# Layer 0 of a two-layer convolution and attention kernel: the keys' convolution as two strips of 64 columns, y summed out of PSUM by VectorE and scaled by GpSimd

## The chip, the cores and the metric

The kernel runs on one core of one Trainium2 chip. The metric is the device time of one execution in microseconds; several executions are timed and their median is given. The profile is one further execution, recorded by the hardware profiler.

## What is computed

The input x is 8 frames of 128 channels and 96 x 96 positions. Layer 0 attends, at each position, from each of the 8 frames to 17 neighbouring positions in all 8 frames (136 keys), and adds a branch from an rgb image. Layer 1 is a second, different attention and is not touched. Cut to what matters (F = 8 frames, T = 17 taps, I = 64 inner channels, P = 9216 positions):

```python
g  = neighborhoods(conv1x1(x, g_w, g_b))          # values, (P, F*T, I)
th = neighborhoods(conv1x1(x, theta_w, theta_b))  # keys, (P, I, F*T)
ph = conv1x1(x, phi_w, phi_b)                     # queries, (P, F, I)
attn = softmax(einsum('pfc,pck->pfk', ph, th))
y = einsum('pfk,pkc->pfc', attn, g)
f_r = relu(a[:, None, :] + b[:, :, None]) / T     # rgb branch, weights from rgb's keys and x's queries
y_r = einsum('pft,pti->pfi', f_r, g_r)
return conv1x1(y, W_w, W_b) + conv1x1(y_r, rgb_W_w, rgb_W_b) + x
```

## The kernel before

A first stage makes the rgb fields, then `layer0` runs, then layer 1. `layer0` is written with a program for each engine and explicit semaphores. It goes over 96 image rows r, and in each over six tiles ct of 16 columns x 8 frames = 128 queries; n = 6r + ct numbers the tiles. A tile's queries are four strips of 32, and each strip sees 336 candidate keys (three far rows of 80, two near rows of 48, and masks remove what is no tap). The order of work is the order of the program on each engine:

- TensorE, for tile n: `scores(n)` into s_ps (L461, f32, four strips of 32 columns, 240 and 96 keys), `values(n-3)` into y_ps (L477, with p_t and p_t_low; L481, the rgb part), `turn_tile(n-2)`, the transposes of the probabilities' high and low halves (L547, L554), then `job_y` and `job_x`, the extra jobs of this tile. `job_y`: y of the image row before is turned (L488) in ct 0 (its first three tiles) and ct 3 (its last three), and the output convolution (L493) is in ct 1 and ct 4. `job_x`: the keys' convolution of image row r+4 (L405, `conv_th`), half the frames in ct 1 and half in ct 2; the queries' convolution of image row r+1 (L424) in ct 3 and ct 4; the values' convolution (L411) in ct 5.
- VectorE, for tile n: `mask_scores(n)` (L752, which gives neg_s and its minimum, and L755), `divide(n-3)` (L767, L770, L774), `take_t(n-2)`, which copies the turned low half to p_t_low (L760), then what this ct adds: g_sum (L727) in ct 0, the output row z (L783) in ct 1 and 5, a half of th (L712) in ct 2 and 3, g_parts' third part (L736) in ct 2, a half of q_all (L718) in ct 3 and 4.
- ScalarE, for tile n: `exp(n)` (L666), f_relu (L660), the copy of the turned high half to p_t (L671), then y_t (L676) in ct 0 and 3, g_parts' other parts in ct 1 and 2, b_all (L631) in ct 3 and 4.
- GpSimd, for tile n: `low_parts(n)`, which makes probs_low (L834), `rgb_weights(n)`, which makes f_rgb (L829), and g_rest (L840) in ct 0.
- SP issues all DMAs: rows of x, windows of values and of rgb's fields, and the stores.

y_ps holds four blocks of 64 columns: three parts of y, not yet divided by the softmax's sum, and the rgb part. `divide` inverts the sum into a small table `factor` (its fourth entry is 1), multiplies all four blocks by it into y_sb, and adds the first three up in SBUF. The keys' convolution has the theta weights twice, in columns 0 to 63 and 64 to 127 of `w_th`, and only output partitions 0 to 63 are read:

```python
pe.matmul(bank[:, 0:HALF], w_th[:, :], x_rows[:, t % XR, h * HF:(h + 1) * HF, :], ...)   # L405
dve.tensor_scalar(th[0:CI, ...], bank[0:CI, 0:HALF]..., B_TH[0:CI], None, ALU.add)       # L712
```

mc_ps, mb_ps and ma_ps are the banks that these convolutions share.

## Time and profile before

| | us |
|---|---|
| median of 3 runs (5163.98 to 5167.58) | 5165.66 |
| the profiled execution | 5170.42 |
| its span, first to last instruction | 5168.6 |
| TensorE matmul busy in the span | 4951.7 (96%) |
| VectorE busy | 4028.7 (78%) |
| ScalarE busy | 3273.4 (63%) |
| GpSimd busy | 3514.4 (68%) |
| mean granted TensorE clock | 0.987 of full speed |

Busy time is the union of an engine's instructions, with matmul ends modelled; it says how full an engine is, not what it waits for. In the timeline a row is a run of like instructions: its start, the time from the first's start to the last's end, engine, line, what is written from what, and in brackets how long the engine sat idle before it and who ended that. PE is TensorE's matmuls, PEld its weight loads, DVE VectorE, ACT ScalarE, POOL GpSimd. An idle that ended with "issue" waited for nothing that the profile shows.

### The profile page before, as it was taken

What the parts mean: (1) busy time and instruction counts of PE and PEld (TensorE: products, weight loads), DVE (VectorE), ACT (ScalarE), POOL (GpSimd) and SP (SyncE); (2) the same over time, 40 slices, a digit from 0 to 9 for tenths busy, and PEclk for the clock granted to TensorE, in tenths of its full rate; (3) what the DMA queues carried; (4) which work ended last, traced back from release to release, by engine and by line L of the source; (5) the groups of instructions that cost most, each with busy time, mean ns of one, the idle gap of its engine ahead of it and who ended that gap; (6) DMA issues with size and microseconds to landing.
All of it is one profiled execution on the core that took longest, in us unless ns stands there. A gap on an engine that the chain in (4) does not pass through costs nothing.

```text
span 5168.6 us, 192271 instructions
## 1 busy us (share of the span) xinstructions
PE 4951.7 (96%) x81042; PEld 3331.6 (64%) x81760; DVE 4028.7 (78%) x8157; ACT 3273.4 (63%) x6635; POOL 3514.4 (68%) x3850
## 2 busy tenths in 40 slices
PE   5999999999999978999999999999999999999999
PEld 4777777777777745666666666666666666666665
DVE  3888888888888877777777777777777778777775
ACT  1666666667666745666666666666666666666666
POOL 1444444444444435888888888888888888888888
PEclk8999999999999989999999999999999999999999
DMA  8666666666666631001001001001001000100000
GB/s 156 131 132 134 133 133 135 133 132 135 135 134 134 134 83 43 14 14 49 14 14 51 14 12 51 14 14 51 14 12 50 14 14 15 48 14 14 14 14 16
DMA packets 619263, 331.94 MB, mean 64 GB/s; under 512 B 583867, under 2 KB 585321, under 8 KB 614121
## 3 DMA queue, kind: packets, MB, share of 16 engines
q1 hardware_dynamic: 618409, 319.60, 26.4%
q8 instruction: 652, 10.68, 0.9%
q14 instruction: 202, 1.65, 0.1%
HBM read 211.25 MB, written 108.28 MB: 62 GB/s over the span
## 4 chain that ended last, share of the span: by engine, by line
PE 53%; DVE 6%; issue 4%; POOL 0%; ACT 0%; DVEq 0%; POOLq 0%; ACTq 0%
PE o_ps L1146 18%; PE st_ps L1133 13%; PE mx_ps L1104 7%; PE st_ps L1131 7%; DVE part_max L1390 4%; PE mx_ps L1112 2%; PE m_ps L1092 2%; PE m_ps L1127 1%; PE m_ps L1160 1%; PE m_ps L1154 1%; PE m_ps L1161 1%; POOL probs_low L1075 0%; DVE v_f L1431 0%; PE mx_ps L1118 0%; DVE v_max L1436 0%
## 5 line engine op out<-in xcount | busy, mean ns | idle before, releaser
L1075 POOL TENSOR_TENSOR probs_low<-probs 128x512 f16<-128x512 f32 x2592 | 2652.6, 1046 | 608.9 <-ACT probs L1293 595.0
L1293 ACT ACTIVATE probs<-st_ps 128x512 f32<-128x512 f32 x2592 | 1498.0, 596 | 994.5 <-PE st_ps L1133 983.0
L1390 DVE TENSOR_REDUCE part_max<-mx_ps 128x2 f32<-128x1024 f32 (+1 forms) x1440 | 1542.5, 1114 | 281.6 <-PE mx_ps L1104 269.9
L1146 PEld LDWEIGHTS o_ps<-v_t,probs 128*128 128x128 bf16 x20736 | 1104.3, 98 | 674.8 <-issue 438.6
L1133 PE MATMUL st_ps<-q_hl,k_hi 128*128 128x512 f32 x2592 | 1498.8, 584 | 3.4 <-DVE q_mx L1401 3.4
L1146 PE MATMUL o_ps<-v_t,probs 128*128 128x65 f16 (+1 forms) x20736 | 1384.4, 196 | 1.9 <-POOL probs_low L1075 1.8
L834 POOL TENSOR_TENSOR probs_low<-probs 128x336 f16<-128x336 f32 x576 | 430.4, 747 | 914.3 <-ACT probs L666 914.2
L1146 PE MATMUL o_ps<-v_t,probs_low 128*128 128x65 f16 x10368 | 1049.8, 193 | 0.0
L1146 PEld LDWEIGHTS o_ps<-v_t,probs_low 128*128 128x128 f16 x10368 | 817.4, 99 | 0.0
L1131 PE MATMUL st_ps<-q_mx,k_lo 128*128 128x512 bf16 x1874 | 715.4, 382 | 0.2 <-ACT probs L1293 0.2
L666 ACT ACTIVATE probs<-neg_s,lifted 128x336 f32<-128x336 f32 x576 | 331.4, 575 | 515.2 <-DVE lifted L755 504.1
L1104 PE MATMUL mx_ps<-k_hi,q_hl 64*128 64x512 f32 (+1 forms) x2880 | 537.1, 435 | 45.7 <-DVE part_max L1390 15.9
L1133 PEld LDWEIGHTS st_ps<-q_hl,k_hi 128*128 128x128 f32 x2592 | 497.8, 192 | 3.2
L461 PE MATMUL s_ps<-th,q_all 128*32 128x240 f32 (+1 forms) x9216 | 454.9, 314 | 2.3 <-issue 2.2
L1104 PEld LDWEIGHTS mx_ps<-k_hi,q_hl 64*128 64x128 f32 x2880 | 227.9, 186 | 344.0 <-issue 211.5
L461 PEld LDWEIGHTS s_ps<-th,q_all 128*32 128x32 f32 x9216 | 242.8, 109 | 320.4 <-issue 229.6
L752 DVE CUSTOM_DVE_ANT_0 neg_s<-s_ps,mask 128x336 f32<-128x336 f32 x576 | 288.6, 501 | 140.8 <-PE s_ps L461 140.4
L1131 PEld LDWEIGHTS st_ps<-q_mx,k_lo 128*128 128x128 bf16 x2592 | 250.9, 97 | 143.6 <-ACT probs L1293 133.3
L671 ACT COPY p_t<-t_high_ps 96x512 bf16<-96x512 bf16 x576 | 327.8, 569 | 23.0 <-PE t_high_ps L547 18.2
L477 PE MATMUL y_ps<-g_far,p_t 80*32 80x192 bf16 x6912 | 317.7, 247 | 16.3 <-ACT p_t L671 5.6
L829 POOL TENSOR_TENSOR f_rgb<-f_relu,rgb_mask 110x128 f32<-110x128 f32 x576 | 333.1, 578 | 0.0
L477 PE MATMUL y_ps<-g_far,p_t_low 80*32 80x128 bf16 x6912 | 299.7, 219 | 5.7 <-issue 5.6
(160 smaller groups left out, 7763.0 us busy)
## 6 DMA issues: line engine op xcount, KB each, us to landing
g_far<-layer_g SPq DMA_DIRECT2D x96, 720.0 KB, 5.6
g_near<-layer_g SPq DMA_DIRECT2D x96, 432.0 KB, 4.9
x_rows<-in_x_dram SPq DMA_DIRECT2D x96, 384.0 KB, 3.8
layer_out<-z_row SPq DMA_DIRECT2D x96, 384.0 KB, 4.7
x_sb<-layer_out SPq DMA_DIRECT2D x32, 1152.0 KB, 9.3
out_dram<-res SPq DMA_DIRECT2D x144, 256.0 KB, 2.0
layer_g<-g_parts SPq DMA_DIRECT2D x96, 288.0 KB, 3.4
gr_win<-rgb_fields_padded SPq DMA_DIRECT2D x480, 33.5 KB
```

Source lines behind the costliest of these rows:

```text
L461: mm = pe.matmul(s_ps[j * STRIP:(j + 1) * STRIP, ct % 2, at:end], q_all[:, r % R2, c0:c0 + STRIP_COLS, :].rearrange("p c f -> p (c f)"), t ...
L477: pe.matmul(y_ps[j * STRIP:(j + 1) * STRIP, 0:parts * CI], p[0:keys, ct % 2, k, j * STRIP:(j + 1) * STRIP], g, start=(k == 0 and p is p_t) ...
L666: act.activation(probs[:, ct % RP, :], neg_s[:, ct % 2, :], ACT.Exp, bias=lifted[:, ct % 2:ct % 2 + 1], scale=-1.0, accum_out=sums[:, ct:c ...
L829: pool.tensor_tensor(f_rgb[:, ct, :], f_relu[:, ct % 2, :], rgb_mask[:, :], ALU.mult).then_inc(f_ready, 1)
L834: pool.tensor_tensor(probs_low[:, ct % RP, :], probs[:, ct % RP, :], high(probs[:, ct % RP, :]), ALU.subtract).then_inc(low_ready, 1)
L1075: pool.tensor_tensor(probs_low[:, kt % RING_P, :], probs[:, kt % RING_P, :], prob_high(kt), ALU.subtract).then_inc(low_done, 1)
L1104: mm = pe.matmul(mx_ps[:, use % MX + n, 0:width], q_hl[half, u, q:q + P], k_hi[half, side, key:key + width], start=True, stop=True)
L1131: pe.matmul(st_ps[:, kt % 2, :], k_lo[:, side, kt * P:(kt + 1) * P], q_mx[:, u, :], start=True, stop=False)
L1133: pe.matmul(st_ps[:, kt % 2, :], k_hi[:, side, kt * P:(kt + 1) * P], q_hl[:, u, :], start=False, stop=True).then_inc(st_done, 1)
L1146: mm = pe.matmul(out, part[:, q * P:(q + 1) * P], some, start=(kt == 0 and q == 0 and n == 0), stop=(kt == KT - 1 and n == 2), skip_group_ ...
L1293: act.activation(probs[:, kt % RING_P, :], st_ps[:, kt % 2, :], ACT.Exp).then_inc(exp_done, 1)
L1390: dve.tensor_reduce(part_max[:, :].rearrange("p (half q s) -> p half q s", half=2, s=SUBS)[:, :, tile, sub], mx_ps[:, use % MX:use % MX + ...
```

## The change

Two parts. `conv_th` runs once an image row, in ct 1, as two matmuls of 64 weight columns, the first half of the frames into partitions 0 to 63 of mc_ps and the second into 64 to 127; the convolutions of queries change banks (first half mb_ps, second mc_ps). `divide` becomes `sum_y` and `scale_y`: VectorE inverts the sum (one element), adds the three parts up out of PSUM into `y_sum`, and copies the rgb part out of PSUM into y_sb; GpSimd multiplies y_sum by the inverse into y_sb.

```diff
-            def conv_th(h, t, bank):
-                pe.matmul(bank[:, 0:HALF], w_th[:, :], x_rows[:, t % XR, h * HF:(h + 1) * HF, :],
-                          start=True, stop=True).then_inc(th_done, 1)
+            def conv_th(t):
+                for h in range(2):
+                    mm = pe.matmul(mc_ps[h * CI:(h + 1) * CI, 0:HALF], w_th[:, h * CI:(h + 1) * CI],
+                                   x_rows[:, t % XR, h * HF:(h + 1) * HF, :], start=True, stop=True,
+                                   skip_group_check=True)
+                mm.then_inc(th_done, 1)
...
-                pe.wait_ge(b_ready, r * 2 + 2)
-                pe.wait_ge(q_ready, r * 2 + 2)
+                pe.wait_ge(b_ready, r * 2 + 1)
+                pe.wait_ge(q_ready, r * 2 + 1)
                 pe.wait_ge(x_loaded[(r + LEAD) % XR], times(r + LEAD, XR))
                 conv_g(r + LEAD)
...
                     pe.wait_ge(y_ready, r * TILES - 3)
+                    pe.wait_ge(rgb_taken, r * TILES - 3)
                     turn_y(0)
...
                     pe.wait_ge(y_ready, r * TILES)
+                    pe.wait_ge(rgb_taken, r * TILES)
                     turn_y(1)
...
                 if more and ct == 1:
-                    conv_th(0, r + LEAD, mc_ps)
-                if more and ct == 2:
-                    pe.wait_ge(g_summed, r + (LEAD + 1))
-                    conv_th(1, r + LEAD, mb_ps)
+                    pe.wait_ge(b_ready, r * 2 + 2)
+                    pe.wait_ge(q_ready, r * 2 + 2)
+                    conv_th(r + LEAD)
                 if ahead and ct == 3:
                     if more:
-                        pe.wait_ge(th_ready, r * 2 + (2 * LEAD + 1))
+                        pe.wait_ge(g_summed, r + (LEAD + 1))
+                    else:
+                        pe.wait_ge(b_ready, r * 2 + 1)
+                        pe.wait_ge(q_ready, r * 2 + 1)
+                    conv_ph(0, r + 1, mb_ps)
+                if ahead and ct == 4:
+                    if more:
+                        pe.wait_ge(th_ready, r * 2 + (2 * LEAD + 2))
                     else:
                         pe.wait_ge(b_ready, r * 2 + 2)
                         pe.wait_ge(q_ready, r * 2 + 2)
-                    conv_ph(0, r + 1, mc_ps)
-                if ahead and ct == 4:
-                    if more:
-                        pe.wait_ge(th_ready, r * 2 + (2 * LEAD + 2))
-                    conv_ph(1, r + 1, mb_ps)
+                    conv_ph(1, r + 1, mc_ps)
...
                 if n > 0:
-                    pe.wait_ge(y_divided, n)
+                    pe.wait_ge(y_summed, n)
+                    pe.wait_ge(rgb_taken, n)
...
-            def take_th(h, t, bank):
-                dve.wait_ge(th_done, t * 2 + h + 1)
+            def take_th(h, t):
+                half = slice(h * CI, (h + 1) * CI)
+                dve.wait_ge(th_done, t + 1)
                 dve.tensor_scalar(th[0:CI, t % TH, 3:3 + WIDTH, h * HF:(h + 1) * HF],
-                                  bank[0:CI, 0:HALF].rearrange("p (f c) -> p c f", f=HF), B_TH[0:CI], None,
+                                  mc_ps[half, 0:HALF].rearrange("p (f c) -> p c f", f=HF), B_TH[half], None,
                                   ALU.add).then_inc(th_ready, 1)
...
-            def divide(n):
-
-                ct = n % TILES
+            def sum_y(n):
+
                 dve.wait_ge(exp_done, n + 1)
-                dve.reciprocal(factor[:, ct, 0:GP], sums[:, ct:ct + 1].broadcast_to([P, GP])).then_inc(inverted, 1)
-                dve.wait_ge(inverted, n + 1)
+                if n >= 2:
+                    dve.wait_ge(y_ready, n - 1)
+                dve.reciprocal(inverse[:, n % 2:n % 2 + 1], sums[:, n % TILES:n % TILES + 1]).then_inc(inverted, 1)
                 dve.wait_ge(pv_done, n + 1)
-                dve.tensor_tensor(y_sb[:, ct, 0:GP + 1, :], y_ps[:, 0:(GP + 1) * CI].rearrange("p (a k) -> p a k", k=CI),
-                                  factor[:, ct, :].rearrange("p (a o) -> p a o", o=1).broadcast_to([P, GP + 1, CI]),
-                                  ALU.mult).then_inc(y_divided, 1)
-                dve.wait_ge(y_divided, n + 1)
-                dve.tensor_reduce(y_sb[:, ct, GP + 1, :], y_sb[:, ct, 0:GP, :].rearrange("p a k -> p k a"),
-                                  AX.X, ALU.add).then_inc(y_ready, 1)
+                dve.tensor_reduce(y_sum[:, n % 2, :], y_ps[:, 0:GP * CI].rearrange("p (a k) -> p k a", k=CI),
+                                  AX.X, ALU.add).then_inc(y_summed, 1)
+                dve.tensor_copy(y_sb[:, n % TILES, 0, :], y_ps[:, GP * CI:(GP + 1) * CI]).then_inc(rgb_taken, 1)
...
+            def scale_y(n):
+
+                r, ct = divmod(n, TILES)
+                pool.wait_ge(inverted, n + 1)
+                pool.wait_ge(y_summed, n + 1)
+                if r > 0:
+                    pool.wait_ge(yt_done, r * 2 - 1 + ct // 3)
+                pool.tensor_tensor(y_sb[:, ct, 1, :], y_sum[:, n % 2, :],
+                                   inverse[:, n % 2:n % 2 + 1].broadcast_to([P, CI]), ALU.mult).then_inc(y_ready, 1)
...
                     low_parts(ct, n)
                     rgb_weights(ct, n)
+                    if n >= 3:
+                        scale_y(n - 3)
```

On TensorE, between the values of the second tile of an image row and the scores of the third, and again up to the fourth's, this stood before:

```order
L554 MATMUL t_low_ps<-ident16f,probs_low 96x128 x3
L493 MATMUL ma_ps<-y_t,w_out 128x384 [waits yt_copied0]
L405 MATMUL mc_ps<-x_rows,w_th 128x384
L461 MATMUL s_ps<-th,q_all 32x240 [waits s_masked]
...
L554 MATMUL t_low_ps<-ident16f,probs_low 96x128 x3
L405 MATMUL mb_ps<-x_rows,w_th 128x384 [waits g_summed]
L461 MATMUL s_ps<-th,q_all 32x240 [waits s_masked]
```

And now:

```order
L560 MATMUL t_low_ps<-ident16f,probs_low 96x128 x3
L495 MATMUL ma_ps<-y_t,w_out 128x384 [waits yt_copied0]
L408 MATMUL mc_ps<-x_rows,w_th 64x384 [waits q_ready,b_ready]
L408 MATMUL mc_ps<-x_rows,w_th 64x384
L463 MATMUL s_ps<-th,q_all 32x240 [waits s_masked]
...
L560 MATMUL t_low_ps<-ident16f,probs_low 96x128 x3
L463 MATMUL s_ps<-th,q_all 32x240 [waits s_masked]
```

The second tile keeps one convolution's place, now two matmuls of 64 weight columns; in the third nothing stands between the transposes and the scores.

On GpSimd, two tiles before:

```order
L834 TENSOR_TENSOR probs_low<-probs 128x336 [waits exp_done0]
L829 TENSOR_TENSOR f_rgb<-f_relu,rgb_mask 110x128 [waits relu_done]
L834 TENSOR_TENSOR probs_low<-probs 128x336 [waits exp_done0]
L829 TENSOR_TENSOR f_rgb<-f_relu,rgb_mask 110x128 [waits relu_done]
L840 TENSOR_TENSOR g_rest<-g_sum 96x512 [waits g_summed]
```

and now:

```order
L840 TENSOR_TENSOR probs_low<-probs 128x336 [waits exp_done0]
L835 TENSOR_TENSOR f_rgb<-f_relu,rgb_mask 110x128 [waits relu_done]
L850 TENSOR_TENSOR y_sb<-y_sum,inverse 128x64 [waits yt_done0,y_summed,inverted0]
L840 TENSOR_TENSOR probs_low<-probs 128x336 [waits exp_done0]
L835 TENSOR_TENSOR f_rgb<-f_relu,rgb_mask 110x128 [waits relu_done]
L850 TENSOR_TENSOR y_sb<-y_sum,inverse 128x64 [waits yt_done0,y_summed,inverted0]
L856 TENSOR_TENSOR g_rest<-g_sum 96x512 [waits g_summed]
```

The new multiply stands behind both old ones of its tile, and ahead of g_rest.

## Rows read from the trace of the kernel before

**Rows 1.** Layer 0's tiles in one window: length; busy PE, PEld, DVE, ACT, POOL; clock.

```profile
110.40:1903.00 1792.60, 1733.83 (x40019) 1287.02 (x40018) 1532.07 (x4781) 1235.76 (x3058) 849.91 (x1248) 0.99 0.62 130
```

**Rows 2.** Timeline, TensorE: scores of tiles 1, 3, 4, 5 and the next image row's first.

```profile
1005.27 0.78 PE L461 MATMUL s_ps<-th,q_all 128*32 128x240 f32 x16
...
1011.16 0.78 PE L461 MATMUL s_ps<-th,q_all 128*32 128x240 f32 x16
1013.82 0.78 PE L461 MATMUL s_ps<-th,q_all 128*32 128x240 f32 x16
1016.75 0.78 PE L461 MATMUL s_ps<-th,q_all 128*32 128x240 f32 x16
...
1023.38 0.78 PE L461 MATMUL s_ps<-th,q_all 128*32 128x240 f32 x16
```

**Rows 3.** Timeline, all engines: from the first tile's scores to the next tile's values.

```profile
1006.23 0.51 DVE L752 CUSTOM_DVE_ANT_0 neg_s<-s_ps,mask 128x336 f32<-128x336 f32 x1 [0.52 <-PE s_ps L461]
...
1006.97 0.57 ACT L666 ACTIVATE probs<-neg_s,lifted 128x336 f32<-128x336 f32 x1 [1.75 <-DVE lifted L755]
...
1007.83 0.56 ACT L671 COPY p_t<-t_high_ps 96x512 bf16<-96x512 bf16 x1
...
1008.45 0.10 PEld L477 LDWEIGHTS y_ps<-g_far,p_t 80*32 80x32 bf16 x4 [0.32 <-ACT p_t L671]
```

**Rows 4.** Timeline, TensorE: the keys' convolution in the second tile.

```profile
1010.42 0.81 PE L405 MATMUL mc_ps<-x_rows,w_th 128*128 128x384 f32 x2
```

**Rows 5.** Timeline, VectorE and GpSimd: the third tile.

```profile
1012.11 0.51 DVE L752 CUSTOM_DVE_ANT_0 neg_s<-s_ps,mask 128x336 f32<-128x336 f32 x1 [0.58 <-PE s_ps L461]
...
1012.73 0.17 DVE L767 RECIPROCAL factor<-sums 128x3 f32<-128x3 f32 x1
...
1013.39 0.37 DVE L774 TENSOR_REDUCE y_sb<-y_sb 128x64 f32<-128x192 f32 x1
...
1013.60 0.75 POOL L834 TENSOR_TENSOR probs_low<-probs 128x336 f16<-128x336 f32 x1 [2.24 <-ACT probs L666]
1013.68 0.41 DVE L760 COPY p_t_low<-t_low_ps 96x512 f16<-96x512 f16 x1
...
1014.30 1.23 POOL L829 TENSOR_TENSOR f_rgb<-f_relu,rgb_mask 110x128 f32<-110x128 f32 x1
1014.54 0.67 DVE L736 TENSOR_TENSOR g_parts<-g_rest 96x512 bf16<-96x512 f32 x1
...
1015.14 0.49 DVE L752 CUSTOM_DVE_ANT_0 neg_s<-s_ps,mask 128x336 f32<-128x336 f32 x1
```

**Rows 6.** Timeline, TensorE: one of the last image rows, third to fifth tile.

```profile
1865.47 0.78 PE L461 MATMUL s_ps<-th,q_all 128*32 128x240 f32 x16
...
1867.42 0.78 PE L461 MATMUL s_ps<-th,q_all 128*32 128x240 f32 x16
...
1868.67 0.27 PE L477 MATMUL y_ps<-g_far,p_t 80*32 80x192 bf16 x4 [0.47 <-ACT p_t L671]
...
1869.88 0.31 PEld L488 LDWEIGHTS ma_ps<-ident,y_sb 128*128 128x128 f32 x3
...
1871.01 0.16 PEld L461 LDWEIGHTS s_ps<-th,q_all 128*32 128x32 f32 x8 [0.55 <-issue]
```

**Rows 7.** A stop within a group of eight (timeline), and the waits for p_t, 300 to 1700.

```profile
1137.16 0.22 PE L481 MATMUL y_ps<-gr_win,f_rgb 110*32 110x64 f32 x1 [2.01 <-issue]
PEld y_ps L477 <- ACT p_t L671: 15.5, 49, 0.4
```

**Rows 8.** Groups by form, 300 to 1700: busy us, mean ns, idle before.

```profile
L770 DVE TENSOR_TENSOR y_sb<-y_ps,factor 128x256 f32<-128x256 f32 x450 | 191.0, 425 | 39.4 <-PE y_ps L481 24.2 <-DVE factor L767 0.7
L405 PE MATMUL mc_ps<-x_rows,w_th 128*128 128x384 f32 x148 | 59.8, 486 | 0.0
```

**Rows 9.** Timeline, TensorE, before the first scores: the values' convolution; f_rgb undisturbed, a tile earlier.

```profile
107.65 0.58 PE L411 MATMUL mb_ps<-w_g,x_rows 128*96 128x64 f32 x2 [1.26 <-ACT b_all L631]
1010.90 0.46 POOL L829 TENSOR_TENSOR f_rgb<-f_relu,rgb_mask 110x128 f32<-110x128 f32 x1
```

More of the change, by code:

```diff
@@ L217, in layer0 @@
         sums = sb("sums", [P, TILES])
-        factor = sb("factor", [P, TILES, GP + 1])
+        inverse = sb("inverse", [P, 2])
+        y_sum = sb("y_sum", [P, 2, CI])
         f_relu = sb("f_relu", [RK, 2, P])
@@ L224, in layer0 @@
         ident16f = sb("ident16f", [P, P], F16)
-        y_sb = sb("y_sb0", [P, TILES, GP + 2, CI])
+        y_sb = sb("y_sb0", [P, TILES, 2, CI])
         y_t = sb("y_t0", [P, 3 * P])
@@ L273, in layer0 @@
         inverted = sem("inverted0")
-        y_divided = sem("y_divided")
+        y_summed = sem("y_summed")
+        rgb_taken = sem("rgb_taken")
         y_ready = sem("y_ready0")
@@ L432, in _ @@
                 if t > 0:
-                    pe.wait_ge(th_ready, 2 * t - 1)
-                conv_th(0, t, mc_ps)
-                if t > 0:
                     pe.wait_ge(th_ready, 2 * t)
-                conv_th(1, t, ma_ps)
-            pe.wait_ge(th_ready, 2 * LEAD - 1)
-            conv_ph(0, 0, mc_ps)
+                conv_th(t)
             pe.wait_ge(g_summed, LEAD)
-            conv_ph(1, 0, mb_ps)
+            conv_ph(0, 0, mb_ps)
+            pe.wait_ge(th_ready, 2 * LEAD)
+            conv_ph(1, 0, mc_ps)
             start_g(0)
@@ L488, in turn_y @@
                     mm = pe.transpose(ma_ps[:, n * P:(n + 1) * P],
-                                      y_sb[:, 3 * h + n, GP:GP + 2, :].rearrange("p a k -> p (a k)"), ident[:, :])
+                                      y_sb[:, 3 * h + n, :, :].rearrange("p a k -> p (a k)"), ident[:, :])
                 mm.then_inc(yt_done, 1)
@@ L606, in _ @@
             pe.wait_ge(y_ready, n)
+            pe.wait_ge(rgb_taken, n)
             turn_y(1)
@@ L650, in _ @@
                 cut_rest(t)
-            for h, bank in enumerate((mc_ps, mb_ps)):
+            for h, bank in enumerate((mb_ps, mc_ps)):
                 take_b(h, 0, bank)
@@ L692, in _ @@
                     if ct in (3, 4) and r + 1 < HEIGHT:
-                        take_b(ct - 3, r + 1, (mc_ps, mb_ps)[ct - 3])
-            for n in (HEIGHT * TILES - 2, HEIGHT * TILES - 1):
-                take_t(n)
+                        take_b(ct - 3, r + 1, (mb_ps, mc_ps)[ct - 3])
+            n = HEIGHT * TILES
+            for m in (n - 2, n - 1):
+                take_t(m)
             for h in range(2):
@@ L739, in _ @@
                 take_g(t)
-                take_th(0, t, mc_ps)
-                take_th(1, t, ma_ps)
+                for h in range(2):
+                    take_th(h, t)
                 take_g_low(t)
-            for h, bank in enumerate((mc_ps, mb_ps)):
+            for h, bank in enumerate((mb_ps, mc_ps)):
                 take_q(h, 0, bank)
@@ L794, in _ @@
                     if n >= 3:
-                        divide(n - 3)
+                        sum_y(n - 3)
                     if n >= 2:
@@ L802, in _ @@
                     if ct in (2, 3) and more:
-                        take_th(ct - 2, r + LEAD, (mc_ps, mb_ps)[ct - 2])
+                        take_th(ct - 2, r + LEAD)
                     if ct == 2 and more:
@@ L813, in _ @@
             for m in (n - 3, n - 2, n - 1):
-                divide(m)
+                sum_y(m)
                 if m < n - 1:
@@ L857, in _ @@
                     pool.memset(g_near[half:half + NEAR, HEIGHT % 2, :, :], 0.0).then_inc(g_zeroed, 1)
+            n = HEIGHT * TILES
+            for m in (n - 3, n - 2, n - 1):
+                scale_y(m)
 def layer1(nc, frames, x_dram, out_dram, g_w, g_b, theta_w, theta_b, phi_w, phi_b, W_w, W_b,
```

5 lines of the change are left out of this document (2 added, 3 removed).

## The prediction

> **What bounds the kernel now.** I read in this order: the page, one window over layer 0, the timeline of one image row, the last image rows, the waits. The change touches layer 0 alone, 1792.6 us of the span [rows 1], and there TensorE is busy 96.7% (1733.8 of 1792.6), VectorE 85% and GpSimd 47%. That says TensorE, but only as an average, so I went into one image row. An image row is six tiles, and I name a tile by the moment its scores start. In the row of [rows 2] the first tile's scores start at 1005.27, the third's at 1011.16, the fourth's at 1013.82, the fifth's at 1016.75 and the next image row's first at 1023.38: 18.11 us. 96 of these are 1739 us; the other 54 us of the window are stops such as the 2.01 us in the middle of a group of eight matmuls that waits for nothing the profile shows [rows 7], and I take them as unchanged.
>
> Inside this image row TensorE waits for work once. The chain is [rows 3]: scores at 1005.27, VectorE's mask at 1006.23, ScalarE's exponential at 1006.97, then, in ScalarE's order, f_relu, then the copy of p_t from 1007.83; the values matmuls of the *next* tile start with its end at 1008.45, 3.18 us after the scores, and TensorE had stood 0.32 us. So there are two limits: TensorE's own work, and a loop of 3.18 us from a tile's scores to the next tile's values. A tile whose extra job is short (the first: only the turning of y) runs into the second limit. Where the tile after it is long, nothing is lost before that wait and nothing can be gained behind it.
>
> **The keys' convolution.** Now it is two matmuls of 384 columns, one in the second tile and one in the third. Each is a pair of passes: the pair at 1010.42 in the second tile spans 0.81 us at 0.486 each [rows 4, 8], so a pass takes the array 0.81 - 0.486 = 0.32 us. From 1010.42 to the scores at 1011.16 are 0.74 = 2 x 0.32 + 0.09 [rows 2, 4]: 0.09 us is what I read as the price of going from matmuls of 128 columns to those of 32. The change puts both halves in the second tile as strips of 64 columns. The scores are four strips of 32, and their 16 passes over 240 and 96 columns span 0.78 us in all [rows 2], less than two passes of 384 one after the other, so strips run side by side. I take the two strips at the time of one matmul of before, 0.64, plus one more switch (128 to 64 to 32 instead of 128 to 32), **+0.09 us** in the second tile, which lies behind the p_t wait and counts in full. Bounds: +0.0 (no price for the switch) and +0.65 (the strips in turn, four passes for two).
>
> In the third tile the job goes away. TensorE's saving there is 2.65 us less 1.95 us, the time of a tile without a job in the last image rows, where no convolution of keys is left (1865.47 to 1867.42) [rows 2, 6]: 0.70 us of work. But the same rows show what that brings. Third tile 1865.47, fourth 1867.42, the fourth's values only at 1868.67 after a wait of 0.47 us for p_t, which is 3.20 us after the third's scores, and the fifth tile's scores at 1871.01. That is 5.54 us for third and fourth tile, against 1011.16 to 1016.75 = 5.59 us with the convolution. **-0.05 us**: of 0.70 us taken off the critical engine the loop through ScalarE gives 0.65 back. Its length hangs on nothing that the change touches: in the first tile and in the third the mask waited for the scores, with VectorE idle before it (the brackets, 0.52 and 0.58 us, of the mask's rows in [rows 3, 5]).
>
> **y on VectorE.** Before: RECIPROCAL of 3, 0.17 us, multiply of 256 out of PSUM, 0.425, reduction, 0.37 [rows 5, 8]; from the start of the first to the start of the p_t_low copy 0.95 us (1012.73 to 1013.68) [rows 5]. After: RECIPROCAL of 1, reduction of 192 out of PSUM, copy of 64 out of PSUM. No row shows either of these. The reduction lies between 0.37 (same count, from SBUF) and 0.425 (more elements, from PSUM); the copy between 0.17 (the RECIPROCAL of 3) and 0.41 (512 elements of f16), nearest the former. With two waits of VectorE on itself gone I take 0.65 us for the three, so VectorE is 0.3 us a tile shorter (bounds 0 and 0.45). Worth: nothing, since the mask is not late where the loop binds. In the fourth tile it now is late: the scores are ready 0.7 us earlier, but the mask, at 1015.14 before [rows 5], still has th and g_parts ahead of it and comes 0.3 us earlier only, 3.7 us after the third tile's scores. p_t follows the mask by 2.2 us (1006.23 to 1008.45, [rows 3]), so 5.9; the fifth tile's values are due at 5.9 + 0.6 = 6.5 by the sum below. 0, with 0.6 us to spare; without that cover it would be the next wait. TensorE's next values wait for y_summed and rgb_taken in place of y_divided; these are over about 2.2 us after the scores, a full microsecond before they are needed: 0.
>
> **y on GpSimd.** A multiply of 64 columns is added to each tile, behind probs_low and f_rgb. Its price is in no row; GpSimd's are 0.75 us for 336 columns and 0.46 for f_rgb's 128 when undisturbed [rows 5, 9]: 1.4 ns a column, which gives 0.46 - 64 x 0.0014 = 0.37 us. Bounds 0.23 (half of f_rgb) and 0.46 (f_rgb). GpSimd has the room on average. But TensorE's turning of y now waits for it, and in one place it comes late. The second turning stands in the fourth tile and needs y of the previous image row's last tile, which is scaled during the *third* tile. There f_rgb is slow: it starts at 1014.30 and takes 1.23 us, not 0.46, with VectorE's g_parts (L736, both inputs in SBUF, 0.67 us from 1014.54) across it [rows 5]. It ends 4.37 us after the third tile's scores. With 0.37 for the scaling y is ready at 4.74. TensorE loads y for that turning 4.41 us after (1869.88 less 1865.47, [rows 6]); before, y came from VectorE at 1013.39 + 0.37 [rows 5], 2.6 us after. So TensorE waits about **+0.32 us** once an image row, on the path, and behind it stand the query convolution and the fifth tile's scores, at 5.54 + 0.32 = 5.86. Bounds: 0.15 and 0.5. The first turning (first tile) needs what is scaled in the sixth; f_rgb is not disturbed there and the sixth tile lasts 3.3 us: no wait.
>
> Here the trace and a rule part. f_rgb started first and was held up, and L736, which started 0.24 us later, took its usual 0.67 us. The Trainium skill (SBUF — State Buffer, "SBUF: two separate sides") says the port pair of VectorE and GpSimd is a lock that whoever starts first keeps for its whole instruction. By that rule VectorE, which now reaches L736 while probs_low runs (1013.60 to 1014.35, [rows 5]), would wait for it some 0.1 us, f_rgb would run undisturbed behind L736, and y would be ready 4.69 us after the scores; the sum would be 5 us smaller. I go by the row.
>
> **Queues and start.** No DMA is added or moved; SP's waits (on z_ready, pv_done, g_ready) follow the same instructions. Before the first scores, the convolution g waits 1.26 us for b_all [rows 9]; the new order asks for the first half of b_all alone, so up to 1.3 us come off once; I take 1. Moving the query convolutions' banks is free: each wait (g_summed, th_ready) is over a tile before.
>
> **The sum.** 0.09 - 0.05 + 0.32 = +0.36 us an image row, for the 91 rows that have all three, +33 us, less 1: +32. The profiled execution took 5170.4 us (span 5168.6), so 5202; the median of the runs is 4.8 lower, so **5197**.
>
> **Rivals.** *The scaling is in time.* If the 64 columns cost next to nothing or f_rgb is disturbed less, the wait falls away and +0.04 an image row is left: +4 us less 1, 5169, no change. For it: only 0.3 us are missing. Against: f_rgb alone ends 0.04 us before TensorE arrives.
>
> *Faster.* The p_t wait shrinks and TensorE's saving counts: 0.70 - 0.09 = 0.61 us x 91 = 56 us, 5110; half of it 5138. It decides in the fourth tile: values less than 3.18 us after the third's scores. For it: TensorE is 96.7% busy, and only 49 of 75 image rows in the middle show the p_t wait, the others having stopped before it [rows 7]; a shorter VectorE could also catch up sooner after such a stop. Against it: the last image rows, which are this very order.
>
> *The strips don't overlap.* Then +0.65 in the second tile: 59 us on top, 5256. The Trainium skill (TensorEngine Tiling (Array Packing), "Tiling Modes") has 128 rows by 64 columns as two tiles that run independently; no row here shows strips of 64, only of 32.
>
> *VectorE becomes late* in the fourth tile, with reductions from PSUM near 0.5 us: up to 0.2 us more an image row, 5215.
>
> **Chances.** Forecast (scaling late by 0.15 to 0.5) 0.52, 5178 to 5214; in time 0.20; faster 0.14; strips in turn 0.06; VectorE late 0.08. 0.2% is 10 us, about what a measurement of this kernel can tell. Slower 0.52 + 0.06 + 0.08 less a little of the lower edge, 0.64; same 0.20; faster 0.14 and a share of the stops that may fall otherwise, 0.16. The range leaves out the faster case and the strips in turn: 5153 to 5218.
>
> **What would show it.** Third tile's scores to fourth's about 1.95 us; the fourth's values after a wait for p_t; at the second turning of y an idle of TensorE ended by GpSimd's y_sb, some 0.3 us, with f_rgb at 1.2 us just before; two strips starting within 0.02 us of each other; VectorE's busy time down by 0.3 us a tile. The prediction is wrong if fourth-tile values start with no wait, or if no wait stands at the turning.

## The result and the profile after

| | before | after |
|---|---|---|
| median, us | 5167.47 (5163.98 to 5168.28, 5 runs) | 5189.45 (5187.25 to 5191.9, 5 runs) |
| ratio after to before | | 1.0044, 95% interval 1.003 to 1.0059 |
| the profiled execution, us | 5170.42 | 5187.25 |
| its span, us | 5168.6 | 5185.5 |

The change makes the kernel 22 us slower; 32 were forecast, and 5189 lies in the range. The agreement is partly luck: the image row became longer than forecast, 25 us in all, and TensorE's stops, forecast as unchanged, fell by 35 us. Layer 0 of the changed kernel in one window, from its first scores on (the same columns as [rows 1]):

```profile
107.75:1921.90 1814.15, 1704.79 (x40022) 1247.55 (x40021) 1367.62 (x4783) 1233.08 (x3059) 1012.52 (x1823) 1.00 0.61 128
```

TensorE has 29 us less work (1704.8 against 1733.8) in 22 us more time; VectorE has 164 us less and GpSimd 163 more. So TensorE waits more than before. The timeline of one image row shows it, first TensorE (start, length, engine, line, what is written from what):

```profile
1016.63 0.78 PE L463 MATMUL s_ps<-th,q_all 128*32 128x240 f32 x16
...
1018.79 0.86 PE L495 MATMUL ma_ps<-y_t,w_out 128*128 128x384 f32 x2
...
1019.58 0.87 PE L408 MATMUL mc_ps<-x_rows,w_th 128*64 128x384 f32 x4
...
1020.38 0.78 PE L463 MATMUL s_ps<-th,q_all 128*32 128x240 f32 x16
...
1022.34 0.78 PE L463 MATMUL s_ps<-th,q_all 128*32 128x240 f32 x16
...
1023.55 0.27 PE L479 MATMUL y_ps<-g_far,p_t 80*32 80x192 bf16 x4 [0.44 <-ACT p_t L679]
...
1025.36 0.52 PE L490 MATMUL ma_ps<-ident,y_sb 128*128 128x128 f32 x3 [0.37 <-issue]
...
1026.46 0.78 PE L463 MATMUL s_ps<-th,q_all 128*32 128x240 f32 x16
```

The scores start the second tile at 1016.63, the third at 1020.38, the fourth at 1022.34, the fifth at 1026.46. The third tile is 1.96 us long, it was 2.66 [rows 2]; the fourth is 4.12, it was 2.93. In the fourth stand two waits: 0.44 us for p_t, which the prediction has from the last image rows [rows 6], and 0.37 us ahead of the turning of y. That one is put down to "issue", but the same stretch on VectorE and GpSimd tells what it waited for:

```profile
1021.96 0.16 DVE L777 RECIPROCAL inverse<-sums 128x1 f32<-128x1 f32 x1
...
1022.04 0.34 DVE L779 TENSOR_REDUCE y_sum<-y_ps 128x64 f32<-128x192 f32 x1
...
1022.30 0.21 DVE L781 COPY y_sb<-y_ps 128x64 f32<-128x64 f32 x1
...
1022.45 0.42 DVE L769 COPY p_t_low<-t_low_ps 96x512 f16<-96x512 f16 x1
...
1022.82 1.77 POOL L840 TENSOR_TENSOR probs_low<-probs 128x336 f16<-128x336 f32 x1 [2.24 <-ACT probs L674]
...
1023.31 0.67 DVE L745 TENSOR_TENSOR g_parts<-g_rest 96x512 bf16<-96x512 f32 x1
...
1024.56 0.45 POOL L835 TENSOR_TENSOR f_rgb<-f_relu,rgb_mask 110x128 f32<-110x128 f32 x1
...
1024.97 0.29 POOL L850 TENSOR_TENSOR y_sb<-y_sum,inverse 128x64 f32<-128x64 f32 x1
```

GpSimd's y_sb ends at 1025.26, and TensorE starts on it at 1025.33 (the loads) and 1025.36. The undisturbed scaling takes 0.29 us; what is late is probs_low, 1.77 us and not 0.75, with g_parts across it, then f_rgb and the scaling in its queue. Before, g_parts started 0.94 us after probs_low and fell on f_rgb [rows 5]; now it is 0.49 us after, since VectorE's y has become shorter. The waits, 300 to 1700 us (sum, count, longest), show that it is so in every image row:

```profile
PEld y_ps L479 <- ACT p_t L679: 69.4, 139, 0.7
...
PE ma_ps L490 <- issue: 27.3, 73, 0.4
```

The p_t wait was 15.5 us in 49 places [rows 7]. For all kernels below I took, over image rows 9 to 88 of the profiled execution, the distance from each tile's scores to the next ones' (medians by tile, worked out from the timeline's starts), and as "stops" what the 80 image rows have beyond these medians in all:

| kernel | tiles 1 to 6, us | sum | stops | median, us | ratio to before, 95% interval |
|---|---|---|---|---|---|
| before | 2.29 3.59 2.66 2.94 3.30 3.32 | 18.11 | 47 | 5167 | |
| after | 2.30 3.74 1.96 4.12 3.30 3.32 | 18.74 | 12 | 5189 | 1.0044 (1.003 to 1.0059) |
| strips alone | 2.29 3.74 1.96 3.56 3.38 3.33 | 18.27 | 47 | 5179 | 1.0025 (1.0016 to 1.0034) |
| y alone | 2.29 3.59 2.66 3.42 3.30 3.32 | 18.59 | 19 | 5182 | 1.0027 (1.0017 to 1.0038) |
| after, scaling first | 2.30 3.74 1.96 3.56 3.30 3.32 | 18.18 | 41 | 5154 | 0.997 (0.996 to 0.998) |
| ... and f_relu first | 2.30 3.46 1.96 3.27 3.30 3.32 | 17.60 | 53 | 5127 | 0.9923 (0.9911 to 0.9936) |
| after, g_parts in tile 5 | 2.29 3.74 1.96 3.56 3.30 3.32 | 18.18 | 45 | 5168 | 1.001 (1.0001 to 1.0019) |
| before, wait in tile 6 | 2.29 3.59 2.66 2.94 3.30 3.92 | 18.70 | 25 | 5192 | 1.0056 (1.0042 to 1.0069) |
| before, wait in tile 2 | 2.29 4.10 2.66 2.94 3.30 3.32 | 18.61 | 31 | 5197 | 1.0066 (1.0053 to 1.0079) |
| three moves | 2.30 3.46 1.96 3.27 3.30 3.32 | 17.60 | 40 | 5101 | 0.9885 (0.9871 to 0.9898) |
| three moves, strips of 32 | 2.30 3.33 1.94 3.27 3.30 3.32 | 17.45 | 47 | 5110 | 0.9891 (0.9874 to 0.9908) |
| before with two moves | 2.29 3.45 2.66 2.99 3.30 3.32 | 18.01 | 48 | 5158 | 0.9984 (0.9974 to 0.9994) |
| that and strips of 32 | 2.29 3.48 1.93 3.69 3.30 3.32 | 18.01 | 42 | 5151 | 0.9971 (0.996 to 0.9981) |
| three moves, old convolution | 2.29 3.30 2.66 2.94 3.31 3.32 | 17.83 | 38 | 5126 | 0.9927 (0.9914 to 0.9941) |

Each ratio is to runs of the kernel before on the same chip, whose medians were 5164 to 5167 us. "After" is the changed kernel. The three moves are the scaling first, f_relu first and g_parts in the second tile, all explained below; the kernel before has no scaling to move, so it gets two. The stops come from one execution of each kernel, and the runs of one kernel lie 5 to 21 us apart, so a difference of stops below some 10 us says little.

The two columns explain the times to about 15 us. After against before: 0.63 us x 91 image rows = +57, stops 12 - 47 = -35, together +22, and 22 were measured.

### The profile page after: what moved, and what is told of

It is laid out like the page before. It is cut to its first block, busy times and chain, and to the rows that moved or that the text cites. A ratio compares the mean times of both kernels' runs of the same rounds, so it can differ in the third digit from the quotient of the medians.

```text
span 5185.5 us, 193609 instructions
## 1 busy us (share of the span) xinstructions
PE 4918.6 (95%) x81042; PEld 3289.4 (63%) x81760; DVE 3863.5 (75%) x8156; ACT 3271.0 (63%) x6635; POOL 3680.2 (71%) x4426
## 4 chain that ended last, share of the span: by engine, by line
PE 53%; DVE 6%; issue 4%; POOL 0%; ACT 0%; DVEq 0%; POOLq 0%; ACTq 0%
PE o_ps L1167 18%; PE st_ps L1154 13%; PE mx_ps L1125 7%; PE st_ps L1152 7%; DVE part_max L1411 4%; PE mx_ps L1133 2%; PE m_ps L1113 2%; PE m_ps L1148 1%; PE m_ps L1181 1%; PE m_ps L1175 1%; PE m_ps L1182 1%; POOL probs_low L1096 0%; DVE v_f L1452 0%; PE mx_ps L1139 0%; DVE v_max L1457 0%
## 5 line engine op out<-in xcount | busy, mean ns | idle before, releaser
L840 POOL TENSOR_TENSOR probs_low<-probs 128x336 f16<-128x336 f32 x576 | 522.9, 908 | 794.0 <-ACT probs L674 783.1
L1445 DVE SCALAR_TENSOR_TENSOR y_hl<-m_ps,v_unscale,y_hl 64x256 fp32r<-64x256 f32 x288 | 139.3, 484 | 183.4 <-ACT y_hl L1300 181.3
```

Of the source, the lines that this page charges most:

```text
L840: pool.tensor_tensor(probs_low[:, ct % RP, :], probs[:, ct % RP, :], high(probs[:, ct % RP, :]), ALU.subtract).then_inc(low_ready, 1)
```

## The experiments

**The scaling first on GpSimd.** Theory A: the turning waits for the scaling because it stands last in GpSimd's tile. By A1 the wait absorbs stops, which come back when it goes; by A2 the number of stops is the program's own and stays at 12 us. Rival B says that the strips carry the loss. The scaling goes ahead of probs_low and f_rgb:

```diff
+                    if n >= 3:
+                        scale_y(n - 3)
                     low_parts(ct, n)
                     rgb_weights(ct, n)
-                    if n >= 3:
-                        scale_y(n - 3)
```

> The changed kernel with GpSimd's scaling of y put ahead of probs_low and f_rgb in each tile, nothing else. Theory A (the loss is the scaling behind probs_low and f_rgb, held up by VectorE's L745 in the third tile): the idle at the second turning of y is gone, third and fourth tile take 5.5 us instead of 6.08, the image row 18.2 instead of 18.74. The time then hangs on the stops that TensorE has in the middle of groups: theory A1 (waits elsewhere absorb stops, so they come back when the wait goes): 5165 to 5180 us. Theory A2 (their number is the program's own and stays at the changed kernel's 12 us): 5135 to 5145 us. Rival B (the loss is the strips and their switches): the time stays at 5185 to 5190.

Measured: 5154.2, ratio 0.997, which is 0.0074 or some 38 us under the changed kernel's. The fourth tile falls from 4.12 to 3.56, and the wait at the turning is gone though g_parts still lies across probs_low; in GpSimd's timeline of this kernel the scaling now stands in front:

```profile
1028.88 0.29 POOL L850 TENSOR_TENSOR y_sb<-y_sum,inverse 128x64 f32<-128x64 f32 x1 [1.99 <-DVE inverse L777]
1029.19 1.78 POOL L840 TENSOR_TENSOR probs_low<-probs 128x336 f16<-128x336 f32 x1
1029.68 0.68 DVE L745 TENSOR_TENSOR g_parts<-g_rest 96x512 bf16<-96x512 f32 x1
```

So theory A holds: what was wrong was the place of 0.29 us in a queue, and it cost 0.56 us an image row. The stops come back, to 41 us, as A1 says, but the time lies between the ranges of A1 (5165 to 5180) and A2 (5135 to 5145).

**Strips alone** (the kernel before with the part of the diff on `conv_th` and the banks, y as before):

> The kernel before with the strips alone, y as before. Third tile 1.96 us, fourth 3.56 with a wait for p_t of 0.45, second tile 3.74 (0.15 more than before, the switches of the column width): image row 18.2 us against 18.1. Theory A1: 5165 to 5180 us, theory A2: 5135 to 5145. Rival B (the strips carry the loss): 5185 to 5190, with the fourth tile above 4.0 us.

**y alone** (the kernel before with `sum_y` and `scale_y`):

> The kernel before with y's part alone (sum and copy out of PSUM by VectorE, scaling by GpSimd last in its tile), the keys' convolution as before in second and third tile. y is ready 4.9 us after the third tile's scores and TensorE comes to its second turning 4.5 us after: a wait of about 0.36 us once an image row, image row 18.45 us. Theory A1 (stops partly absorbed): 5165 to 5185; theory A2: 5195 to 5200. Rival B (y's part costs nothing): 5160 to 5170 with no wait at the turning and the fourth tile at 2.94.

Measured 5179.2 and 5182.3. The strips take the third tile from 2.66 to 1.96, and give all of it back: second tile +0.15, fourth +0.62, fifth +0.08, where I take VectorE to be late. y alone costs 0.48 us in the fourth tile, and its stops are 19 us, not 47. Each part alone is slower than before, and in the image row they add up: 0.16 + 0.48 = 0.64 against 0.63. In time 12 + 15 stand against 22 us, which the intervals don't tell apart; the stops fall by nothing with the strips, by 28 us with y, and by 35 with both. The times are as A1 has them; the wait of y alone was expected at 0.36 us an image row, and is 0.48.

**f_relu ahead of the exponential**, on top of the scaling first (ScalarE; the added wait stands in `rgb_relu`, in ct 0):

```diff
+                    act.wait_ge(b_ready, r * 2 + 2)
...
-                    exp(ct, n)
                     rgb_relu(r, ct, n)
+                    exp(ct, n)
```

> e1 with ScalarE's f_relu ahead of its exponential instead of behind it, so that the copy of p_t starts some 0.3 us sooner. If the loop scores, mask, exponential, f_relu, copy of p_t is what binds the first and the third tile (theory A), first plus second tile lose 0.28 us and third plus fourth 0.29, the image row goes from 18.2 to 17.6 and the time is 50 to 55 us below e1. Rival C (TensorE's own work binds, the wait for p_t is only where a stop lands): within 10 us of e1.

Measured 5127.3, which is 27 us under the kernel with the scaling first alone, where 50 to 55 were expected. The tiles give what was expected, 0.58 us an image row or 53 us; 12 us more stops take some of it back, and the rest, about 14 us, I can't place. The loop from the scores to p_t was what gave the strips' saving back: it becomes 0.29 us shorter, and the second and the fourth tile, the two that wait behind a short tile, by 0.28 and 0.29 us each. The loop in this kernel's timeline, scores, mask, exponential and copy with no f_relu between them:

```profile
1021.34 0.78 PE L463 MATMUL s_ps<-th,q_all 128*32 128x240 f32 x16
...
1022.29 0.51 DVE L762 CUSTOM_DVE_ANT_0 neg_s<-s_ps,mask 128x336 f32<-128x336 f32 x1 [0.98 <-PE s_ps L463]
1023.03 0.58 ACT L675 ACTIVATE probs<-neg_s,lifted 128x336 f32<-128x336 f32 x1 [1.74 <-DVE lifted L765]
...
1023.61 0.56 ACT L680 COPY p_t<-t_high_ps 96x512 bf16<-96x512 bf16 x1
```

From scores at 1021.34 to the copy's start are 2.27 us; in [rows 2, 3] they are 2.56.

**The stops.** The prediction left them alone, and they fell from 47 to 12 us. Three theories stand in the expectations. By D they hang on the time from g_parts in the third tile to the next image row's loads; by L any lengthening of the image row makes them fewer; by P they belong to the changed program's own instructions and a wait changes nothing. Two kernels add a wait of some half a microsecond to the kernel before, in other places, and nothing else. Ahead of `start_g` in ct 5:

```diff
+                    pe.wait_ge(exp_done, r * TILES + 6)
```

> The kernel before with one wait added: in the sixth tile TensorE's values' convolution waits for ScalarE's exponential of the same tile, about 0.5 us once an image row, so the image row should be 18.6 us instead of 18.11. The question is the stops (46.6 us over 80 image rows before, 12 in the changed kernel, 19 with y's part alone). Theory D: they depend on the time from the third tile (where VectorE ends g_parts, whose store and whose load of g_far follow) to the next image row's loads, which this wait lengthens: stops 15 to 20 us, time 5175 to 5185. Theory L: any lengthening of the image row does it, wherever: the same here. Theory P (the stops belong to the changed program's own instructions): stops stay near 46 us, time 5205 to 5213.

Ahead of the output convolution in ct 1:

```diff
+                    pe.wait_ge(exp_done, r * TILES + 2)
```

> The kernel before with the same kind of wait in the second tile (TensorE's output convolution waits for the exponential of this tile), about 0.45 us once an image row, ahead of the third tile: image row 18.55. Theory D: it lies outside the stretch that matters, stops stay 40 to 50 us, time 5200 to 5210. Theory L: stops 15 to 20 us, time 5175 to 5185. Theory P: as D.

Measured 5192.4 and 5196.5. About half a microsecond of waiting (waits of the first of the two, 300 to 1700):

```profile
PE mb_ps L411 <- ACT probs L667: 28.5, 73, 0.7
```

costs 0.59 and 0.50 us an image row, and takes 22 and 16 us of the stops away: over the same 80 image rows 47% and 40% of the price. The times agree for the first (29 us slower where the tiles alone give 54) and less for the second (34 where they give 46). Stops and times of both kernels lie between the ranges of the theories (D and L 15 to 20 us of stops, P some 46; for the second kernel D as P), so none of the three is right as it stands. A wait alone isn't enough either: with the strips alone the fourth tile is 0.62 us longer, but the image row only 0.16, and the stops stay at 47. What the table has is a pattern by length: the four kernels with an image row of 18.59 to 18.74 us have 12 to 31 us of stops, all those of 18.3 and less 38 to 53.

The traces tell more of what a stop is. Counting TensorE's recorded instructions from the start (loads, matmuls and waits), every idle over 0.6 us between 115 and 1900 us that is put down to "issue", 33 in the kernel before, 9 in the changed one and 318 in the 14 kernels together, stands at the same place of a block of 256, at remainder 193 to 195. The profile's page of the kernel before has a DMA queue of packets to match, one of 16384 bytes for each 256 of TensorE's 166313 instructions (packets, MB, share of the engines):

```profile
q8 instruction: 652, 10.68, 0.9%
```

In all 318 TensorE goes on 1.2 to 1.7 us after the end of such a packet (once 2.4); the stop of [rows 7], 1135.15 to 1137.16, follows the packet from 1134.40 to 1135.77. I read the stops as waits for TensorE's own instructions to arrive. In the kernel before 322 such places are crossed, and most without a stop: there the packet started some 1.5 us after the place before, in the stops 3.4 us after it (medians). In the stretch from 1.5 to 3.3 us after the place before, the load of g_far was under way in 79% of the stops and 29% of the other places. That g's traffic makes the packets late fits this, but no kernel was built to show it, nor does any show why the changed kernel has so few.

**g_parts' third part in the fifth tile** (in the changed kernel, VectorE's `take_g_low` at ct 4 in place of ct 2):

> The changed kernel with VectorE's third part of g_parts (L745) done in the fifth tile instead of the third. If it is what holds GpSimd up in the third tile, probs_low there takes 0.75 us instead of 1.77, y is ready before the second turning, the fourth tile takes 3.56 instead of 4.12 and the image row 18.2. The store of g and the load of g_far start some 6 us later; theory D then has more stops than e1's 41 us, 50 or more: 5165 to 5185. Rival: the hold has another cause, and the fourth tile stays at 4.1.

Measured 5167.9. The fourth tile is 3.56 again with the scaling at the queue's end, as expected: with no g_parts across it probs_low is short, and the groups on GpSimd (300 to 1700; busy us, mean ns, idle before) tell it. This kernel:

```profile
L840 POOL TENSOR_TENSOR probs_low<-probs 128x336 f16<-128x336 f32 x449 | 363.1, 809 | 657.9 <-ACT probs L674 657.7
```

The changed one:

```profile
L840 POOL TENSOR_TENSOR probs_low<-probs 128x336 f16<-128x336 f32 x446 | 408.3, 916 | 617.1 <-ACT probs L674 608.3
```

Undisturbed it is 0.75 us; 916 is 0.17 more in the mean, 1.0 us once in six tiles. Here 0.06 or 0.4 us an image row are left, for it meets g_parts in the fifth tile, where nothing waits for y:

```profile
1021.31 0.68 DVE L745 TENSOR_TENSOR g_parts<-g_rest 96x512 bf16<-96x512 f32 x1
1021.34 1.25 POOL L840 TENSOR_TENSOR probs_low<-probs 128x336 f16<-128x336 f32 x1 [2.79 <-ACT probs L674]
```

probs_low ends 0.60 us after g_parts here (1022.59 and 1021.99), and in the changed kernel 0.61 (1024.59 and 1023.98), though there it had started first. So its length across g_parts is its lead over g_parts, and g_parts' 0.67, and 0.61 more: nothing that it did before g_parts' end shows in its time. That is how 0.67 us can cost 1.02.

The stops move too: before the change 35 of the 47 us lay in the first tile, here 2, and 34 lie in the third and 20 in the fifth (the fourth gives 9 back). Their sum is 45 us, where theory D had 50 or more. A stop stands at a block's end of TensorE's program; in which tile blocks end with a stop goes with the place of g's work.

**g_parts in the second tile**, on top of the scaling and f_relu first; ScalarE's second part and VectorE's third go to ct 1, where ScalarE's first part stands already, VectorE's ahead of z:

```diff
-                    if ct == 2 and more:
+                    if ct == 1 and more:
                         cut_rest(r + LEAD)
...
+                    if ct == 1 and more:
+                        take_g_low(r + LEAD)
                     if ct in (1, 5) and r > 0:
                         take_z(ct // 5, r - 1)
```

> e4 with g_parts' second and third part (ScalarE's copy and VectorE's L745) done in the second tile instead of the third, so that the store of g and the load of g_far start about 2.5 us sooner while TensorE's work is e4's: image row 17.6. Theory D: the stops fall from e4's 53 us to 20 or less, time 5085 to 5100. Theory L and P: stops stay, time as e4's, 5120 to 5130.

Measured 5101.2, the fastest here. No tile's median moves; the ratio goes from 0.9923 to 0.9885, 20 us, of which the stops are 13, and the rest I can't place. Theory D had 20 us of stops or less and is wrong with 40; L and P had 5120 to 5130 us and are wrong too.

**Strips of 32 columns**: four of them for the keys, the width that the scores use (`for j in range(4)`, columns and partitions 32 j on, the frames' half j // 2).

> The whole change with the three moves so far (the scaling ahead of probs_low, f_relu ahead of the exponential, g_parts taken in the second tile, which together gave 5101 us), and the keys' convolution as four strips of 32 columns, the width that the scores have, so that TensorE does not switch its column width once more in the second tile. If the extra switch costs what the second tile showed when the strips came (3.59 to 3.74 us, +0.15), and the tile's other waits leave it visible, the second tile falls from 3.46 to between 3.31 and 3.37 us, the image row from 17.60 to about 17.47, and the time to 5089 (5085 to 5094). The rival says that the second tile is now set by the loop from the scores to p_t, not by TensorE's own work: then the second tile stays at 3.46 and the time at 5101.

The tile falls as expected, 3.46 to 3.33, and the image row to 17.45. The time does not, 5109.8 where 5085 to 5094 were expected; its ratio's interval covers 0.9885. The two ran on different chips, four runs each, and the profiled executions, from which the table's rows come, took 5101.7 with strips of 32 and 5108.7 with those of 64. So the price of the change of width is shown in the tile, and its gain in time is not. TensorE in this kernel:

```profile
1022.19 0.86 PE L496 MATMUL ma_ps<-y_t,w_out 128*128 128x384 f32 x2
...
1022.98 0.85 PE L409 MATMUL mc_ps<-x_rows,w_th 128*32 128x384 f32 x8
...
1023.65 0.75 PE L464 MATMUL s_ps<-th,q_all 128*32 128x240 f32 x16
```

From the output convolution to the strips 0.79 us and on to the scores 0.67, where the strips of 64 have 0.79 and 0.80 (1018.79, 1019.58, 1020.38 above). Split at the start of the second half of the frames, the medians over 74 to 77 image rows are:

| us | kernel before | strips of 64 | strips of 32 |
|---|---|---|---|
| output convolution to first half | 0.70 | 0.79 | 0.79 |
| first half to second half | 0.32 | 0.37 | 0.35 |
| second half to scores | 0.42 | 0.42 | 0.32 |

A change of width costs 0.09 to 0.10 us wherever one stands, from 128 to 64 or 32 and from 128 or 64 to 32. And the second pair of strips of 64 starts 0.05 us later behind the first than a second matmul of 128 columns does.

**What the change is worth behind the moves.** Three kernels with f_relu first and g_parts in the second tile: neither part of the change, the strips (of 32) alone, the new y (scaling first) alone.

> The kernel before, with nothing of the change, but with f_relu ahead of the exponential and g_parts taken in the second tile. It tells what the change is worth once its two waits are gone. If the strips' gain (third tile 2.66 to 1.96 us) was only given back by the loop through ScalarE, this kernel keeps its third tile at about 2.66 and its third and fourth tile together at 5.3 to 5.6, against 5.23 in the kernel with the change: image row 17.7 to 17.9, time 5110 to 5128 beside the other's 5101. The rival says that the change is worth nothing even then, since the loop alone sets both pairs of tiles: image row 17.6, and 5101 us.

> The same as the kernel with four strips of 32 columns and the three moves, but y is taken out of PSUM as before the change, by VectorE alone with the multiplication in it. It tells whether the y part of the change pays by itself. When the strips stood alone the fifth tile was 3.38 us against 3.30 with the whole change, VectorE being late there by 0.08: if that is still so, the fifth tile reads 3.35 to 3.40 and the time is 5 to 10 us above the kernel with both parts. The rival: with f_relu out of the way nothing in the fifth tile waits for VectorE, and the two are within 3 us of each other.

> The fourth corner: the three moves (scaling first, f_relu ahead of the exponential, g_parts in the second tile) with the new y, but the keys' convolution as before, in the second and third tile. In the kernel with neither part VectorE stood idle only 0.09 us in the second to fourth tile (9.10 us together), and in the one with the strips alone 0.13 us (9.10 us as well), so I read that VectorE sets both. The new y takes some 0.45 us a tile from it. Then TensorE's own work should set these tiles here: the pair of the third and fourth at 2.66 + about 2.9 = 5.55 to 5.6 us as in the kernel before, the second at 3.31 to 3.46, image row 17.8 to 17.95, time 5140 to 5155; VectorE idle in the three tiles 0.8 us or more. The change's parts are then worth more together (18.01 to 17.45) than the sum of each alone (0 and 0.1 to 0.2). The rival says that the new y alone gives all of it: image row at or under 17.6, 5110 or less. A second rival says that y was never the point: 18.0 again, 5158.

| image row / time, us | old y | new y |
|---|---|---|
| old convolution | 18.01 / 5158 | 17.83 / 5126 |
| strips of 32 | 18.01 / 5151 | 17.45 / 5110 |

With the old y the strips give nothing in the image row, as before; with the new y 0.38 us. The expectations for the first two kernels were wrong: the third and fourth tile did not get shorter by the moves alone, and the old y costs 41 us beside the strips, not 0 to 10. The third had the image row right (17.8 to 17.95) and the time not (5140 to 5155). The timeline of the kernel with strips and the old y has the reason:

```profile
1021.56 0.58 ACT L670 ACTIVATE probs<-neg_s,lifted 128x336 f32<-128x336 f32 x1 [1.05 <-DVE lifted L761]
1021.64 0.42 DVE L776 TENSOR_TENSOR y_sb<-y_ps,factor 128x256 f32<-128x256 f32 x1
1022.10 0.37 DVE L780 TENSOR_REDUCE y_sb<-y_sb 128x64 f32<-128x192 f32 x1
1022.14 0.56 ACT L675 COPY p_t<-t_high_ps 96x512 bf16<-96x512 bf16 x1
1022.39 0.41 DVE L766 COPY p_t_low<-t_low_ps 96x512 f16<-96x512 f16 x1
...
1022.90 0.27 PE L478 MATMUL y_ps<-g_far,p_t 80*32 80x192 bf16 x4 [0.57 <-DVE p_t_low L766]
```

p_t is there at 1022.70, p_t_low at 1022.80: with f_relu out of ScalarE's way the other half of the loop, VectorE's y ahead of p_t_low, comes last. And the masks of the second to the fifth tile wait for no scores any more (median gap 0.00). VectorE's gaps from the second tile's mask to the fifth's add up to 0.37 us here and 0.31 with neither part, against 1.30 with the new y and the old convolution (medians of the 80 image rows; the expectation's 0.13 and 0.09 were too low). So VectorE is the bound there, and the y part of the change is what lifts it.

## Why the prediction was right, and where not

- **Second tile, +0.09.** Measured +0.15. The overlap of the strips was right, and so were one more change of width and its price, 0.09. What was missing are 0.05 us in the strips themselves: their second pair starts 0.37 us after the first, where two passes of 128 columns stood 0.32 apart.
- **Third and fourth tile, -0.05.** 5.60 before; 1.96 + 3.56 = 5.52 with the scaling out of the way: -0.08. Right in mechanism and size; the cause is shown by f_relu's move: the loop gives 0.62 of 0.70 us back. The last image rows of the trace of before had it (1.95, and a wait of 0.47, where 1.96 and 0.44 were measured).
- **The turning of y, +0.32.** The mechanism and the place are right, the size is the term that failed: 4.12 - 3.56 = +0.56, outside its bounds of 0.15 to 0.5. Scaling measured 0.29 where 0.37 was taken. But the step "f_rgb is disturbed", taken over from the trace of before, left g_parts where it was against GpSimd's queue, though the prediction says itself, in the paragraph on the rule, that VectorE now reaches g_parts while probs_low runs. VectorE's y takes 0.49 us from the RECIPROCAL to the p_t_low copy (1021.96 to 1022.45), where 0.65 was forecast and 0.95 stood before, so g_parts came while probs_low still had 0.26 us to go, and held it 1.02 us, where f_rgb had been held 0.77. y was ready at 1025.26 - 1020.38 = 4.88, not 4.74. The rest is the 0.07 us from that end to TensorE's load (1025.33), which I had left out: 4.95 less 4.41 is 0.54. The kernel with the scaling first and the one with g_parts elsewhere both take the 0.56 away.
- **Stops unchanged.** Wrong: -35 us, which is what brought the sum back to the forecast. The term was put at nothing without a reason. Two kernels with only a wait show 40 to 47% of its price back in stops. By the traces the stops go with late packets of TensorE's own instructions; what brings them down to 12 us in the changed kernel stays open.
- **The start, -1.** First scores at 110.40 before and at 107.75 after: -2.7. But the two kernels with only a wait, whose start is that of the kernel before, have 109.42 and 108.75, so a term of 1 us can't be told from such scatter.
- **VectorE.** 0.3 us a tile was taken off it; 164 us over 576 tiles are 0.29. That this is worth nothing was right for this kernel and wrong as a lesson, since behind the two waits it is worth 41 us.
- **Rivals.** "Strips don't overlap" is out: the four passes of 384 columns span 0.87 us, two of before took 0.81. "In time" is what the order scaling-first makes, and gives 5154. "Faster" needed the p_t loop shorter, and is what f_relu first does. "VectorE late" is out for this kernel: the reduction out of PSUM took 0.34 us and not 0.5, and with the scaling first nothing is left in the fourth tile beyond the wait for p_t.
- **Two small slips.** The third tile's time before is 2.66 us by [rows 2], not 2.65. And a wait of 0.15 us gives 5182 by the prediction's own sum, where the lower end of the forecast's band has 5178. Neither changes the sum.

The Trainium skill's rule (SBUF — State Buffer, "SBUF: two separate sides"), that whoever starts first keeps the shared port pair, would have had g_parts wait for probs_low by 0.26 us. Here, as in [rows 5], the first starter by the profile was the one held, 0.75 to 1.77 us, and g_parts took its usual 0.67; it is so in all of the 73 image rows between 300 and 1700 us in which the two meet. In the kernel with strips and the old y the same pair agrees with the rule: probs_low from 1018.78 took 0.75, and g_parts, from 1019.20, took 0.87 in place of 0.67 and ended 0.54 us after it. That one of the two is held as a whole fits all these rows; that the first starter keeps the ports does not.

## What to carry to other kernels

Look at where the last image rows or tiles do less of the work: they are the trace of a kernel without it, and show what its removal frees. When work goes to an idle engine, price its place in that engine's queue, in the tile in which its neighbours are disturbed, before its own duration; here 0.29 us of scaling cost 0.56 at the queue's end and nothing at its head. And a change that moves work off a bound which is not yet reached isn't worth nothing: try it again once the waits ahead of it are gone; these two parts cost 22 us as they came, and with three reorderings the same kernel is 64 us under the one before (0.9885). The two of these reorderings that the kernel before can have give it 7 us (0.9984).

## What the runs showed of the hardware

- An operation of GpSimd that VectorE's two-input operation from SBUF meets can take longer by more than that operation lasts: 0.75 to 1.77 us across one of 0.67. It ended 0.60 to 0.61 us after VectorE's operation, whether it had started 0.49 us before it or 0.03 after; f_rgb (0.46 undisturbed) ended 0.32 after it [rows 5]. In another kernel the first starter kept its time. What decides was not found.
- Strips of 64 and of 32 columns in f32 run side by side (0.87 and 0.85 us for two halves of 384 columns), and a change of width costs TensorE 0.09 to 0.10 us.
- A reduction of 192 out of PSUM to 64 takes VectorE 0.34 us, a copy of 64 out of PSUM 0.21; a multiply of 64 by one column takes GpSimd 0.29.
- TensorE's stops of more than 0.6 us stand at every 256th of its instructions or not at all, and end 1.2 to 1.7 us after a packet of 16384 bytes of the profile's "instruction" queue. They aren't a constant of the program: 12 to 53 us in 80 image rows, fewer where the image row is longer, and in other tiles where g's work is moved.
